# The expert product of a sparse layer turned round, the first lot's side work moved among the convolutions, and four row buffers at a transition

## The diff under test

It has three parts. In the sparse 1024-wide layer the up product takes the weights as the stationary operand and the tokens as the moving one, so that the hidden units come out on the partitions; the transposes and the bias loads go, and the bias is a column of a table, transposed once. Among the convolutions the looks, the softmax of lot 0 and the first weight splits get other places in the lists, two convolutions begin before the correlations are all out, and the first gate product waits for 14 residuals. At the transition the first four tiles have a row buffer each.

```diff
+        bias_T = st[:].rearrange("p t s -> p (t s)")[:, 0:E1 * HCD].rearrange("p (e j) -> p e j", e=E1)
-        bias_rows = X[:].rearrange("p t c -> p (t c)")[:, 0:2 * FD].rearrange("p (b n) -> p b n", b=2)
+        bias_rows = X[:].rearrange("p t c -> p (t c)")[0:E1, 0:FD]
+        def row_slot(i, t):
+            if i == 2 and 2 <= t < LOT:
+                return rows16[1][:, t]
+            return rows16[i][:, t % ROW_RING[i]]
...
# SyncE: bias_load of each slot goes; once, in the shared part:
-                        sp.wait_ge(out_stored, 32)
+                    if m // HCD == 2:
+                        sp.wait_ge(out_stored, 16)
+                        sp.dma_start(bias_rows, b1_d[0:E1]).then_inc(bias_in, 16)
...
# ScalarE, row buffers and the first lot
             def row_slot_free(eng, i, t):
+                if i == 2 and t < LOT:
+                    return
...
-            for t in range(12, TILES):
-                own_part(t)
+            own_part(12)
+            softmax0(0)
+            own_part(13)
             act.wait_ge(scales0_ok, 1)
-            for j in range(SPLIT_AHEAD):
-                weights_hi(j)
-            softmax0(0)
+            weights_hi(0)
+            own_part(14)
+            weights_hi(1)
+            weights_hi(2)
+            own_part(15)
+            weights_hi(3)
+            comb_rows(0)
             root(1, LOT, TILES, 2)
-            comb_rows(0)
...
+                elif m == 1:
+                    for stored in rows_stored[1]:
+                        act.wait_ge(stored, 16 * LOT // 2)
...
# ScalarE, sparse part: straight from h, and in the same turn
-                nc.scalar.activation(hT16[:, t % 2, 0], ps[:, 5:7, :]..., ACT.Copy,
+                nc.scalar.activation(hT16[:, t % 2, 0], h[:, t % 2, :]..., ACT.Copy,
             for t in range(SLOT_TILES):
                 gelu_wide(t)
-                if t:
-                    wide_hi(t - 1)
-            wide_hi(SLOT_TILES - 1)
+                wide_hi(t)
...
# VectorE, first lot
-            for t in range(LOT + 1):
-                residual(t)
+            residual(0)
+            look0(PAIRS - 3)
+            residual(1)
+            residual(2)
+            look0(PAIRS - 2)
+            residual(3)
+            residual(4)
...
-            look0(PAIRS - 3)
-            residual(8)
-            look0(PAIRS - 2)
-            residual(9)
             look0(PAIRS - 1)
             peaks0_in()
+            residual(8)
+            residual(9)
+            widen(1, 5, 2, peak0_T)
             residual(10)
-            widen(1, 5, 2, peak0_T)
-            residual(11)
             logits0_home(0, LOT)
             softmax0_in(0, LOT)
+            residual(11)
             glu_scales(1, 5, pow2_0, scale0, unscale0, float(C * C), scales0_ok)
             residual(12)
+            weigh0(0, 0, LOT)
+            residual(13)
             weights_lo(0)
-            residual(13)
+            residual(14)
             weights_lo(1)
-            weigh0(0, 0, LOT)
-            residual(14)
             weights_lo(2)
             residual(15)
+            weights_lo(3)
             norm_fast(1, LOT, TILES, 2, normed_ok[0])
-            weights_lo(3)
...
# VectorE, sparse part
+                    dve.wait_ge(bias_back, 1)
+                    link(nc.vector.tensor_copy(bias_T, ps[:, 2, 256:256 + HCD * E1].rearrange("p (j e) -> p e j", j=HCD)))
...
+                e = dve.value_load(tmap[0:1, t:t + 1], min_val=0, max_val=E1 - 1)
-                nc.vector.scalar_tensor_tensor(out=h[:, b, :], in0=ps[...], scalar=unscale[:, 0:1],
-                                               in1=bias_rows[:, b], op0=ALU.mult, op1=ALU.add)
+                nc.vector.scalar_tensor_tensor(out=h[:, b, :]..., in0=ps[...], scalar=unscale[:, 0:1],
+                                               in1=at(bias_T, e).unsqueeze(2).broadcast_to((P, HCD, P)),
+                                               op0=ALU.mult, op1=ALU.add)
...
                 if t + 1 < SLOT_TILES:
                     wide_rows(t + 1)
-                if t:
-                    wide_lo(t - 1)
                 if t >= 2:
                     wide_answers(t - 2)
-            wide_lo(SLOT_TILES - 1)
+                wide_lo(t)
...
# TensorE, first lot
+            pe.wait_ge(vol_out, 1)
+            conv_features(0)
+            conv_features(1)
+            pe.wait_ge(vol_out, 2)
+            conv_volume(0)
+            conv_volume(1)
...
+            logits0(2)
+            peaks_across(1, peak0, 2, 5)
             conv(10)
-            logits0(2)
             logits0(3)
             conv(11)
-            peaks_across(1, peak0, 2, 5)
-            conv(12)
             peaks_back(1, peak0_T, 2, 5)
-            for t in range(13, TILES):
+            for t in range(12, TILES):
                 conv(t)
+            comb_T0(0)
+            pe.wait_ge(x1_ok, TILES - 2)
+            gate_up(0)
             pe.wait_ge(x1_ok, TILES)
-            gate_up(0)
-            comb_T0(0)
             gate_up(1)
...
# TensorE, sparse part
-                for half in range(2):
-                    cols = slice(512 * half, 512 * half + 512)
+                for j in range(HCD):
+                    out = ps[:, 2 * b + j // 4, j % 4 * P:(j % 4 + 1) * P]
+                    units = slice(j * P, (j + 1) * P)
                     for k in range(KC):
-                        ins = parts(ps[:, 2 * b + half, :], x16T[:, b, 0, k, :], x16T[:, b, 1, k, :], w[:, 0, k, cols], w[:, 1, k, cols], k == 0, k == KC - 1)
+                        ins = parts(out, w[:, 0, k, units], w[:, 1, k, units], x16T[:, b, 0, k, :], x16T[:, b, 1, k, :], k == 0, k == KC - 1)
...
-                if t >= 1:
-                    wide_units_T(t - 1)
                 if t >= 2:
                     wide_down(t - 2)
-            wide_units_T(SLOT_TILES - 1)
```

More of the change, by code:

```diff
@@ L405, in token_mixers @@
         out_stored = sem("out_stored")
-        bias_in = [sem(f"bias_in{b}") for b in range(2)]
+        bias_in = sem("bias_in")
+        bias_back = sem("bias_back")
         def row_tile(m):
@@ L467, in rows_store @@
                 sp.wait_ge(n_low, (1 + i) * TILES + t + 1)
-                sp.dma_start(rows_d[t * P:(t + 1) * P], rows16[1 + i][:, t % ring].rearrange("p v c -> p (v c)").bitcast(F32)).then_inc(rows_stored[i][t % ring], 16)
+                sp.dma_start(rows_d[t * P:(t + 1) * P], row_slot(1 + i, t).rearrange("p v c -> p (v c)").bitcast(F32)).then_inc(rows_stored[i][t % ring], 16)
             def comb_store(g):
@@ L567, in _ @@
                 if m % HCD == 3 and m > HCD:
-                    if m // HCD == LOTS - 1:
-                        sp.wait_ge(out_stored, 32)
+                    if m // HCD == 2:
+                        sp.wait_ge(out_stored, 16)
+                        sp.dma_start(bias_rows, b1_d[0:E1]).then_inc(bias_in, 16)
                     out_store(m // HCD - 1)
[L571 to L580, removed]
             out_store(LOTS - 1)
-            for t in range(2, SLOT_TILES):
-                bias_load(t)
             sp.wait_ge(added, 16 * SLOT_TILES)
@@ L783, in rows_hi @@
                 row_slot_free(act, i, t)
-                nc.scalar.activation(rows16[i][:, t % ROW_RING[i], 0], rows32[i][:, t % 2], ACT.Copy).then_inc(n_high, 1)
+                nc.scalar.activation(row_slot(i, t)[:, 0], rows32[i][:, t % 2], ACT.Copy).then_inc(n_high, 1)
             def rows_home(i, t, into, bank):
@@ L996, in wide_hi @@
             def wide_hi(t):
-                act.wait_ge(g_hT, SLOT_TILES + t + 1)
+                act.wait_ge(g_h, SLOT_TILES + t + 1)
                 if t >= 2:
@@ L1001, in wide_hi @@
                     act.wait_ge(s_dn, SHARED_STEPS)
-                nc.scalar.activation(hT16[:, t % 2, 0], ps[:, 5:7, :].rearrange("p b (j n) -> p (b j) n", n=P), ACT.Copy,
+                nc.scalar.activation(hT16[:, t % 2, 0], h[:, t % 2, :].rearrange("p (j n) -> p j n", n=P), ACT.Copy,
                                      scale=scale[:, 0, 2:3]).then_inc(g_high, 1)
@@ L1170, in rows_lo @@
                 dve.wait_ge(n_high, i * TILES + t + 1)
-                b = t % ROW_RING[i]
-                nc.vector.tensor_tensor(rows16[i][:, b, 1], rows32[i][:, t % 2], rows16[i][:, b, 0], ALU.subtract).then_inc(n_low, 1)
+                nc.vector.tensor_tensor(row_slot(i, t)[:, 1], rows32[i][:, t % 2], row_slot(i, t)[:, 0], ALU.subtract).then_inc(n_low, 1)
             def rows_home(i, t, into, bank):
@@ L1668, in wide_lo @@
                 dve.wait_ge(g_high, SLOT_TILES + t + 1)
-                nc.vector.scalar_tensor_tensor(out=hT16[:, t % 2, 1], in0=ps[:, 5:7, :].rearrange("p b (j n) -> p (b j) n", n=P),
+                nc.vector.scalar_tensor_tensor(out=hT16[:, t % 2, 1], in0=h[:, t % 2, :].rearrange("p (j n) -> p j n", n=P),
                                                scalar=scale[:, 0, 2:3], in1=hT16[:, t % 2, 0], op0=ALU.mult, op1=ALU.subtract).then_inc(g_low, 1)
@@ L1679, in wide_bias @@
```

(28 more changed lines are left out.)

## The program it belongs to

```python
# block 0
x = x + relu(conv1x1(concat(ln_c(x), local_5x5_correlations(ln_c(x)))))
t = x + moe0(ln(x))            # 16 experts, 8 chosen, softmax weights, silu(g) * u, width 192
# block 1
x = t + moe1(ln_c(t))          # 8 experts, 2 chosen, gelu(x w1) * (x w3), width 256
t = x + ffn(ln(x))

# ffn: a shared expert and 2 chosen of 8, width 1024
hs  = gelu(x @ Ws1.T + bs1)
acc = hs @ Ws2.T + bs2
h = gelu(einsum('btd,efd->btef', x, W1) + b1)
y = einsum('btef,edf->bted', h, W2) + b2
out = SCALE * (acc + einsum('bted,bte->btd', y, gates))
```

## Where the time went without the edit

| | us |
|---|---|
| time, median of 3 runs (lowest, highest) | 1094.7 (1093.26, 1097.23) |
| profiled execution, its time | 1093.14 |
| profiled execution, its span | 1091.4 |
| TensorE busy over the span | 931.5 (85%), mean granted clock 0.932 |
| VectorE, ScalarE, GpSimd busy | 690.0, 458.0, 368.3 |
| convolutions, 50 to 70 us: TensorE, VectorE busy | 20.0, 11.5 of 20, granted clock 0.50 |
| first lot, 90 to 110 us: TensorE, VectorE busy | 10.6, 12.3 of 20, granted clock 0.50 |
| transition, 680 to 700 us: TensorE busy | 2.7 of 20, granted clock 0.50 |
| sparse part, each 40 us from 840 to 1040 us: TensorE busy | 40.0, granted clock 1.00 |
| one slot of the sparse part: bias on VectorE, GELU and high part on ScalarE, low part on VectorE | 1.28, 1.06, 1.10, 1.28 |
| last three scatters begin at | 1073.18, 1077.72, 1082.44 |

### Its profile

One profiled execution on the slowest core, in us unless ns is written; L12 is line 12 of the kernel. 1 busy time (PEld: TensorE's weight loads), 2 busy tenths in 40 slices (PEclk: granted clock), 3 DMA queues, 4 the chain that ended last, 5 costly groups with the idle time before them and its releaser, 6 DMA issues.

```text
span 1091.4 us, 19734 instructions
## 1 busy us (share of the span) xinstructions
PE 931.5 (85%) x6751; PEld 604.9 (55%) x6751; DVE 690.0 (63%) x1386; ACT 458.0 (42%) x685; POOL 368.3 (34%) x335
## 2 busy tenths in 40 slices
PE   3695799899999999999268885499787999999995
PEld 3452365565666566566245553267454777777773
DVE  6967466568568767965767765488774545454542
ACT  2323565533464333332247674377532333333331
POOL 5610122233333333332047775100031344334432
PEclk9765899999999999999779998599979999999998
DMA  7600311166366776661216754932133544454441
GB/s 251 201 1 1 75 58 54 61 185 203 112 187 195 203 198 211 190 181 43 97 59 207 222 185 122 221 86 90 58 97 98 132 120 119 123 135 120 118 115 20
DMA packets 71247, 140.56 MB, mean 129 GB/s; under 512 B 10819, under 2 KB 36600, under 8 KB 71155
## 3 DMA queue, kind: packets, MB, share of 16 engines
q1 hardware_dynamic: 56755, 115.70, 34.5%
q0 software_dynamic: 14400, 23.60, 10.4%
HBM read 122.36 MB, written 16.91 MB: 128 GB/s over the span
## 4 chain that ended last, share of the span: by engine, by line
PE 43%; issue 28%; POOL 12%; DVE 10%; DMA 4%; ACT 3%; POOLq 0%; SPq 0%; ACTq 0%; DVEq 0%
POOL h L668 12%; PE ps L1713 10%; PE ps L1714 10%; PE ps L1715 9%; PE ps L1708 4%; PE ps L1767 2%; PE ps L1970 2%; PE ps L1768 1%; DVE R L1479 1%; PE ps L2065 1%; PE ps L2063 1%; PE ps L2064 1%; DVE hT L1585 1%; DVE st L1041 1%; DMA R<-answers_by_choice 1%
## 5 line engine op out<-in xcount | busy, mean ns | idle before, releaser
L668 POOL TENSOR_TENSOR h<-h,R 128x512 f32<-128x512 f32 x96 | 127.5, 1328 | 334.5 <-ACT h L810 273.2
L1713 PE MATMUL ps<-R 128*128 128x512 f16 (+1 forms) x448 | 155.7, 360 | 23.7 <-DVE X L1100 9.4
L1714 PE MATMUL ps<-R 128*128 128x512 f16 (+1 forms) x448 | 155.6, 359 | 0.0
L1715 PE MATMUL ps<-R 128*128 128x512 f16 (+1 forms) x448 | 155.4, 359 | 0.0
L1246 DVE TENSOR_TENSOR h<-ps,h 128x512 f32<-128x512 f32 x96 | 66.2, 690 | 119.3 <-POOL h L668 119.0
L816 ACT ACTIVATE hT<-h 128x512 f16<-128x512 f32 x96 | 60.4, 630 | 177.4 <-DVE h L1246 171.5
L994 ACT ACTIVATE h<-h 128x1024 f32<-128x1024 f32 x39 | 41.2, 1057 | 175.1 <-DVE h L1686 175.1
L720 POOL DMA_INDIRECT out_tokens<-ybuf,token x39 | 61.8, 1585 | 153.6 <-DVE ybuf L1676 147.4
L1713 PE MATMUL ps<-R,hT 128*128 x390 | 106.4, 273 | 2.0 <-DVE h L1542 1.1
L1713 PE MATMUL ps<-R,xcur 128*128 x234 | 89.8, 384 | 21.0 <-issue 16.0
L1841 PE MATMUL ps<-R,hT 128*128 128x256 f16 x384 | 104.7, 273 | 2.5 <-DVE hT L1250 2.5
(11 more groups left out here) (327 smaller groups left out, 1988.8 us busy)
## 6 DMA issues: line engine op xcount, KB each, us to landing
R<-weights_by_expert SPq DMA_DIRECT2D x192, 128.0 KB, 3.6
R<-in_w SPq DMA_DIRECT2D x46, 512.0 KB, 3.9
spare<-in_w SPq DMA_DIRECT2D x42, 512.0 KB, 4.2
X<-in_b SPq DMA_DIRECT2D x39, 512.0 KB, 3.9
R<-in_wgu SPq DMA_DIRECT2D x32, 192.0 KB, 5.5
R<-in_wd SPq DMA_DIRECT2D x8, 384.0 KB, 5.4
X<-answers_by_choice POOLq DMA_DIRECT2D x6, 512.0 KB, 10.7
X<-in_x SPq DMA_DIRECT2D x4, 512.0 KB, 6.1
```

The source lines that it names most:

```text
L668: pool.tensor_tensor(s_gate[:, b], s_gate[:, b], combs[:, n % RING], ALU.mult).then_inc(m_comb, 1)
L1713: nc.tensor.matmul(out, a_hi, w_hi, start=start, stop=False)
L1714: nc.tensor.matmul(out, a_hi, w_lo, start=False, stop=False)
L1715: return nc.tensor.matmul(out, a_lo, w_hi, start=False, stop=stop)
```

## On the chip

Slower: a run takes 4.0% more time than it did.

The changed kernel takes 1138.33 us (median of 4 runs, 1137.91 to 1142.45) against 1094.57 us (4 runs, 1093.26 to 1097.23) for the kernel before. The ratio is 1.0405 with a 95% interval of 1.0374 to 1.0436: slower by 4%. The profiled execution's span is 1140.7 us, 49.3 us longer than before. It is of the slowest of the four runs, 1142.45 us, so the parts read from it add up to some 5 us more than the 43.8 us between the medians.

What follows compares the result with a forecast made beforehand. The prediction took TensorE to stay the bound in the sparse part. Its gains, 27 (sparse part) + 3 (end) + 9 (first lot) + 4 (transition) = 43 us, gave 1052 us, 8 in 10 between 1042 and 1065 us.

Steps and rivals of the forecast that it cites:

- I expect 2.74 us: Sparse up product: 48 products of 128 columns at 0.057 us each, against 2.58 us a tile for twelve of 512 columns.
- The forecast slot of 5.7 us: Sparse part: the time TensorE would need for one tile after the change, where a tile took 6.4 us.
- The gain of 27 us in the sparse part: Sparse part: 0.88 us of float32 transposes removed, products slightly longer, net 0.72 us a tile, 27 us in all.
- The rival: Sparse up product: if fresh weights can't hide, 48 products take 4.8 us, kernel near 1130 us; slower got 0.04.
- VectorE and ScalarE would not bind: Sparse part: their new loop of bias, GELU, high and low part takes 4.8 us, under TensorE's 5.7 us.
- The first lot, 9 us: Before the first gate product: TensorE's 9.4 us wait for the last residual goes by reordering work; 9 us gained.
- The transition, 4 us: At the transition: the third row buffer's 4.1 us wait for a store goes with four buffers; 4 us gained.
- The end, 3 us: At the end: the last down product no longer waits behind transpose and split, scatters then bind; 3 us gained.

## Looking back

### Why the prediction was wrong

**The main cause.** The kernel grew by 4% because TensorE's sequencer, the unit that hands it its matmuls, could not feed the turned sparse part. Each block of weights is found through the slot's expert number in a register, and each new block costs an instruction on registers ahead of its matmul. The traces show these about 0.13 us apart, before and after. Cut into 48 matmuls of 128 columns, the up product needs 32 of them in a slot instead of 8: they take 4.2 us, where the columns take 2.7 us. The up product rose from 2.58 to 4.28 us and a slot from 6.41 to 8.11 us. With the expert fixed when the program is built, and nothing else changed, the same 48 matmuls ran 0.056 us apart and the kernel took 1053.5 us instead of 1138.3 us.

**The step that failed: "I expect 2.74 us" for the 48 products.** They took 4.28 us. The step took 0.057 us a matmul from four transposes with a weight load each. Those have addresses that are fixed in the program, and the up product's are not. The price was right for the matmul and the load (0.056 us with fixed addresses) and left the register instructions out. The timeline of the kernel before does not show them and TensorE never stood still for them, because matmuls of 256 and 512 columns hid them; but the view of each line does, four for each of two lines in one up product, all within 0.9 us (window 909.3 to 910.4 us, the second of the two):

```profile
L1714 PEldq FUSED_REGOPS  x4: 46/46/46, 909.5 to 910.3; - x4
```

At that pace 32 need 4.2 us, so the trace of the kernel before could have given the price.

**A second term was left out: the sequencer's read of the expert number.** It takes 0.6 to 0.7 us ahead of the down product. Before, the sequencer was ahead of the engine and the read hidden. In the changed kernel the sequencer comes to it only when it is through with the up product's addresses, and the float32 transposes that could have covered it are gone. From the transposes of the fetched rows to the next product it became 0.87 us instead of 0.23 us, and the down product held TensorE 0.32 us longer. The forecast slot of 5.7 us, 1.54 us for the up product and these 0.96 us make 8.2 us; 8.11 us were measured. In the kernel before with its up product only cut into 128-column pieces, the read ran beside the transposes that are still there, and TensorE had no wait before the down product. As an estimate from these rows, 49 register instructions at 0.13 us and two reads of 0.65 us are 7.7 of the 8.1 us of a slot: the sequencer's list had become the bound.

**The gain of 27 us in the sparse part** was the other side of the same terms. With the expert fixed a slot took 5.78 us, near the 5.7 us foretold, which is 24 us less in 38 slots, and the kernel 1053.5 us against 1052 foretold. The step would have held, within 3 us, for a kernel whose weights have fixed addresses, and that kernel was not the one at hand.

**The rival: fresh weights can't hide behind 128 columns, near 1130 us.** Its time was close by luck, and its cause was wrong. With the expert fixed there are as many fresh weights, and they do hide. With one register instruction for three matmuls instead of two (the low part of the weights left out) the 48 ran at 0.056 us again and the kernel took 1065.4 us. And the kernel before, its product only cut into 128-column pieces and not turned, took 1164.6 us against 1093.8 us. The chance of 0.04 for slower was far too low, since the one row behind the price of a matmul differed from the new matmuls in where its address came from.

Two statements of the Trainium skill bear on this. In "TensorE: Matmul & The Clock Gate", section "Back-to-back issue gap", a stream of weight loads and 128-column matmuls is said to sustain about 81 ns a matmul, while the gap of a single one at full clock is N/2.4 + 2.5 ns, or 56 ns. This case's runs differ from the first figure, and the measurement decides: a stream of 48 such pairs with fixed addresses ran 56 ns apart, and it took 89 ns a matmul (4.28 us / 48) with two register instructions for three matmuls. Here it was the register instructions that made the difference, not the weight loads. In "Perfetto Trace Analysis", section "Sequencer Loop", a sequencer reads an instruction, pushes it into the engine's queue if it is an engine instruction, and begins to execute it itself if it is a control instruction. The traces agree: with 32 register instructions in the up product TensorE started a group of three only every 0.25 us, and waited for no other engine.

**VectorE and ScalarE would not bind: held.** Their loop for one slot was put at 4.8 us; the four durations it was added up from make 4.7 us. In the changed kernel VectorE waited 2 us a slot for the up product, and with the fixed expert a slot of 5.8 us was still TensorE's, 40.0 us busy of 40, though VectorE then waited only 0.3 us a slot for the up product (9.1 us in 27).

**The first lot, 9 us: held at the gate product, and the layer behind it gained a little more.** From the correlations to the first gate product it was 72.8 us before (35.12 to 107.95) and 62.5 us after (33.84 to 96.31), 10.4 us less; 62.3 us with the fixed expert. The combine product of GpSimd, which had waited for the combine weights, came 15.6 us earlier when the 1.3 us ahead of the correlations are taken off, and 12.2 us were left at the transition (10.8 us with the fixed expert). The forecast counted only TensorE's wait of 9.4 us. It knew that the combine weights would leave earlier and gave that no time.

**The transition, 4 us: held.** It took 7.9 us instead of 11.5, 3.6 us less. With the sparse part put back and these two parts kept the kernel took 1074.1 us against 1093.8 us, 19.7 us less for 13 foretold. In the profiled execution of that run the granted clock was 1.00 from 45 to 50 us, where it was 0.50 in the others, so it flatters them: with both parts and the clock at 0.50 there, the sparse part's first bias sum came 14.1 us earlier in the changed kernel and 13.9 us with the fixed expert.

**The end, 3 us: 1.3 us came.** From the last bias sum to the end of the span it was 23.9 us before and 22.6 us after. With the fixed expert, whose span is 1051.0 us and last bias sum at 1029.7 us, it was 21.3 us, 2.6 us less than before.

What stays open is why a register instruction that is shown as 46 ns comes only every 0.13 us. One for three matmuls stayed hidden in the up product, except that 0.36 us a slot still appeared ahead of the down and up products.

### What to carry to other kernels

Before a matmul with a run-time address is cut shorter, count the new addresses as well as the columns. Here a new address cost TensorE's sequencer about 0.13 us, so two of them in a group of three matmuls set a floor of 0.25 us: free at 256 columns (0.33 us of columns) and binding at 128 (0.17 us). The view of a line lists its register instructions and when the first and last of them began, even where they cost nothing yet; busy time and timeline do not show them. Add up the sequencer's whole list for a slot, the reads of the expert number included, and ask what a removed piece of work could have covered. And when an engine waits for "issue" in a place where it never did, look at its own list of instructions before looking at other engines.

### What the runs showed of the hardware

- An instruction on registers is shown as 46 ns on TensorE's sequencer, and they followed each other about 0.13 us apart: 8 in 0.9 us in the kernel before, 32 in 4.2 us in the changed kernel.
- A register read for a later product, hidden before, came to light as well: the first matmul of the down product waited 12.6 us in 25 slots, 0.5 us a slot, though its own instructions had not changed. The read is 0.30 us for the load and 0.15 us for the registers, and 0.6 to 0.7 us passed from its start to the next address. With the fixed expert that read was still there and the wait was gone. In these traces the work of the sequencer was hidden where it was ahead of the engine: in the kernel before it began on the up product 1.0 us before its first matmul, in the changed kernel 0.1 us.
- A weight load of 128 columns is shown as 98 ns and yet 48 of them, each for new weights, fitted behind matmuls 0.056 us apart with the fixed expert. Its shown duration is no price.
- Whether the register address belongs to the stationary or to the moving operand made no difference to the pace: 0.25 us for three matmuls in the turned product and in the one that was only cut.
